# The last row tile's aggregation in four column groups, and the next layer's rows fetched and split within the layer

**Profile.** How to read it: one execution, slowest core, us unless ns; L and a number is a source line. 1 busy time by engine, 2 the same in 40 slices (tenths; PEclk the granted TensorE clock), 3 DMA queues, 4 the chain that set the end, 5 groups by cost and what they waited for, 6 DMA issues and landing times.

```text
span 2445.4 us, 34419 instructions
## 1 busy us (share of the span) xinstructions
PE 2311.5 (95%) x12804; PEld 1176.3 (48%) x12804; DVE 1418.9 (58%) x2647; ACT 563.9 (23%) x743; POOL 192.8 (8%) x304
## 2 busy tenths in 40 slices
PE   8466999998999999999998999999999998999997
PEld 4323555553555555555543555555555554444443
DVE  4695444445467777777665366666666666233332
ACT  2594222223121111111223222222222213200000
POOL 0601011100000000000000000000000000011110
PEclk9787999999999999999999999999999999999999
DMA  7394766665044444444435034444444434144342
GB/s 288 146 384 166 247 219 215 219 214 177 1 146 119 119 118 118 122 120 121 119 107 165 1 109 118 117 119 119 119 120 119 120 106 137 59 141 144 129 152 73
DMA packets 121153, 345.56 MB, mean 141 GB/s; under 512 B 22046, under 2 KB 55838, under 8 KB 103170
## 3 DMA queue, kind: packets, MB, share of 16 engines
q1 hardware_dynamic: 106306, 293.46, 37.7%
q0 software_dynamic: 14768, 51.03, 6.2%
HBM read 210.34 MB, written 76.39 MB: 117 GB/s over the span
## 4 chain that ended last, share of the span: by engine, by line
PE 82%; DVE 5%; ACT 3%; DMA 3%; issue 2%; SPq 2%; POOL 2%; DVEq 0%; ACTq 0%; POOLq 0%
PE bank L755 45%; PE bank L701 22%; PE bank L674 6%; PE bank L686 4%; PE bank L722 2%; ACT junk L819 2%; SPq L436 1%; DMA blocks<-x_turned 1%; PE bank L619 1%; DVE xT L1280 1%; POOL xn L542 1%; DVE cmax L1191 1%; DMA arow<-in_adj 1%; POOL xt L542 1%; DVE v L1115 1%
## 5 line engine op out<-in xcount | busy, mean ns | idle before, releaser
L755 PE MATMUL bank<-v,pT 128*128 128x512 f16 x5632 | 1249.1, 380 | 5.4 <-DVE pT L1135 2.9
L755 PEld LDWEIGHTS bank<-v,pT 128*128 128x128 f16 x5632 | 549.9, 98 | 634.0 <-issue 11.8
L701 PE MATMUL bank<-xT,qT 128*128 128x512 f16 (+1 forms) x3168 | 617.4, 354 | 0.5 <-DVE qT L1168 0.5
L701 PEld LDWEIGHTS bank<-xT,qT 128*128 128x128 f16 x3168 | 293.1, 98 | 312.3 <-DVE qT L1168 1.0
L674 PE MATMUL bank<-w,xT 128*128 128x512 f16 x1056 | 241.6, 390 | 27.7 <-DVE v L1115 20.8
L861 ACT ACTIVATE pT<-columns 128x1408 f16<-128x1408 f32 x80 | 110.2, 1377 | 563.1 <-DMA columns<-blocks 563.1
L901 ACT ACTIVATE arow<-arow,negmax,const 128x2708 f32<-128x2708 f32 x44 | 116.3, 2643 | 385.7 <-DVE negmax L1209 202.9
L1069 DVE STREAM_TRANSPOSE blocks<-arow 128x2688 f32<-128x2688 f32 x40 | 119.1, 2978 | 121.2 <-ACT arow L901 121.2
L1144 DVE SCALAR_TENSOR_TENSOR pT<-bank,ascale,pT 128x512 f16<-128x512 f32 x132 | 89.9, 683 | 167.0 <-ACT pT L883 166.9
L674 PEld LDWEIGHTS bank<-w,xT 128*128 128x128 f16 x1056 | 104.9, 100 | 160.4 <-issue 24.6
L1191 DVE TENSOR_REDUCE cmax<-arow 128x1 f32<-128x512 f32 (+1 forms) x264 | 158.7, 614 | 2.5
(11 more groups left out here) (175 smaller groups left out, 1276.8 us busy)
## 6 DMA issues: line engine op xcount, KB each, us to landing
arow<-in_adj SPq DMA_DIRECT2D x71, 1354.0 KB, 6.5
columns<-blocks SPq DMA_DIRECT2D x640, 88.0 KB, 2.1
turned_adjacency<-pT SPq DMA_DIRECT2D x22, 1376.0 KB, 5.6
pT<-turned_adjacency SPq DMA_DIRECT2D x22, 1376.0 KB, 5.9
x_rows<-xn POOLq DMA_DIRECT2D x66, 256.0 KB, 2.4
x_turned<-xt SPq DMA_DIRECT2D x264, 64.0 KB, 4.6
xr<-x_rows POOLq DMA_DIRECT2D x66, 256.0 KB, 3.1
blocks<-x_turned SPq DMA_DIRECT2D x66, 256.0 KB, 3.4
```

The costliest lines, as they stand in the source:

```text
L701: last = nc.tensor.matmul(b[:, 0:w], qT[:, s, qh, k, :], xT[:, xh, k, 512 * c:512 * c + w], start=(n == 0), stop=(n == 3 * KD - 1))
L755: last = nc.tensor.matmul(out_bank[s][:, :], pT[:, s, ph * TILES + k, :], v16[:, k, vh, :], start=(k == 0 and ph + vh == 0), stop=(k == TI ...
```

**Timings so far.**

| | before |
|---|---|
| time, median of 3 | 2446.54 us |
| profiled execution: its own time / its span | 2446.91 us / 2445.4 us |
| TensorE busy (x matmuls) | 2311.5 us, 95% (x12804) |
| VectorE / ScalarE busy | 1418.9 us, 58% / 563.9 us, 23% |
| chain that ended last: PE / DVE / ACT / DMA / issue | 82% / 5% / 3% / 3% / 2% |
| aggregation matmuls, busy (x) | 1249.1 us (x5632), the largest group |
| mean granted TensorE clock | 0.974 |

**Computes.**

```python
def _L0_gnn_ref(x, adj, W, b):            # layer 0
    deg = adj.sum(axis=1); dis = (deg + 1e-8) ** (-0.5)
    return ((dis[:, None] * adj * dis[None, :]) @ x) @ W.T + b
def _L1_gnn_ref(H, A, W_Q, W_K, W_V):     # layer 1; layer 2 adds A to the scores instead
    scores = (H @ W_Q) @ (H @ W_K).T * A / sqrt(512)
    return softmax(scores, axis=1) @ (H @ W_V)
def _L3_gnn_ref(x, adjacency, node_degree, W, b):   # layer 3
    pooled = a_norm @ x + x
    return relu(pooled @ W + b)
x = _layernorm(x + layer(x, adj, ...))    # four times, one after the other
```

**Modification.** The last row tile's 20 rows fill fewer than 32 columns of the array. Its 64 matmuls now load 128x32 weights each, dealt in turn to four column groups, which write four parts of 32 rows of the bank. VectorE copies the bank to `upd`, and one float32 matmul with a constant `fold` matrix adds the four parts back into the bank; in layers 0 to 2 it stands after the second projection of the next layer. The ring grows from five slots to ten, in `blocks` and `columns`. In layer 0 the fetches and splits run three tiles behind the row tiles (its loop is unrolled for it). In the attentions four splits come after the last scores, five or six between the groups of the last tile, and the rest after its update and beside the projections of the next layer.

```diff
...
 PROJECTED = TILES // 3
 SUMMED_AT = (7, 14)
 GROUPS = P // SQ
-X_RING = 5
-X_EARLY = 13
+X_RING = 10
+X_LAG = 3
+X_DONE = 11
 MOVES = 8
...
         engine.wait_ge(semaphore, value)
-def over_tiles(engine, body, first=0, end=TILES):
+def over_tiles(engine, body, first=0, end=TILES, unrolled=False):
+    if unrolled:
+        for t in range(first, end):
+            body(t, t % 2)
+        return
     for t in range(first, FIRST):
         body(t, t % 2)
     with engine.Fori(FIRST, LOOP_END - 1, 2) as t:
...
         xt = sb("xt", [P, 2, D])
         ident = sb("ident", [P, P])
         ones = sb("ones", [P, P])
+        fold = sb("fold", [P, P])
         bcol = sb("bcol", [P, 2, KD])
         colsum = sb("colsum", [P, 2 * KD])
         mhalf = sb("mhalf", [P, TILES])
...
         x_stage = [xn[:, 0, :], xn[:, 1, :], xt[:, 0, :], xt[:, 1, :]]
+        def x_arrival_slot(t):
+            r, half = t % X_RING, X_RING // 2
+            return (blocks_flat, columns_flat)[r // half][:, (r % half) * D:(r % half + 1) * D]
         def x_arrived(t):
-            return blocks_flat[:, (t % X_RING) * D:(t % X_RING + 1) * D].rearrange("p (i k n) -> p i k n", i=GROUPS, k=KD)
+            return x_arrival_slot(t).rearrange("p (i k n) -> p i k n", i=GROUPS, k=KD)
         def x_arrivals(l, t):
...
         constants_set = sem("constants_set")
         ident_zero = sem("ident_zero")
         ident_set = sem("ident_set")
+        fold_step = sem("fold_step")
+        parts_taken = sem("parts_taken")
+        parts_folded = sem("parts_folded")
         job_done = sem("job_done")
         job_taken = sem("job_taken")
         centred = sem("centred")
...
             def fetch_turned(l, t):
                 sp.wait_ge(xt_out[t % 2], per_slot(l - 1, t, t % 2, XT_OUT))
-                if t < X_RING:
+                if t >= X_RING:
+                    sp.wait_ge(x_lo_done, l * TILES + t - X_RING + 1)
+                elif l > 1:
                     for h in range(2):
-                        at_least(sp, moved[h], (l - 1) * INNER * MOVED)
-                else:
-                    sp.wait_ge(x_lo_done, l * TILES + t - X_RING + 1)
-                at = (t % X_RING) * D
-                sp.dma_start(blocks_flat[:, at:at + D], xt_dram[l - 1, t]).then_inc(x_back[t % X_RING], 16)
+                        sp.wait_ge((moved if t < X_RING // 2 else half_lo)[h], (l - 1) * INNER * (MOVED if t < X_RING // 2 else 1))
+                sp.dma_start(x_arrival_slot(t), xt_dram[l - 1, t]).then_inc(x_back[t % X_RING], 16)
             load(0, 0, 0)
             load(0, 1, 1)
...
                         move(l, t, s)
                     if not last:
                         load(l, t + 2, s)
-                    elif l < 2:
+                    elif l == 0 or l == 1 and t == LAST:
                         load(l + 1, t - LAST, s)
                     if l == 0:
+                        if t >= 2:
+                            fetch_turned(1, t - 2)
                         if not first:
                             store_turned(0, t - 1, 1 - s)
                         if not is_tail(t):
                             keep(t + 1, 1 - s)
-                    elif not (isinstance(t, int) and t < 2):
+                    elif not (isinstance(t, int) and (t < 2 or is_tail(t))):
                         store_turned(l, t - 2, s)
                     if isinstance(t, int) and t == 1:
                         sp.wait_ge(v_ready, (l + 1) * TILES)
...
                 if l == 3:
                     for t in range(2):
                         sp.wait_ge(kept[t], 16 * TILES // 2)
-                over_tiles(sp, body)
-                if l == 1:
-                    sp.wait_ge(q_ready, TILES)
-                    sp.dma_start(m16[:, :, :, :].rearrange("p h k n -> p (h k n)"), split_dram[STORED[M2]]).then_inc(m16_in, 16)
-                if l < 3:
+                over_tiles(sp, body, unrolled=l == 0)
+                if l == 0:
+                    fetch_turned(1, TILES - 2)
+                    store_turned(0, TILES - 1, 1)
+                    fetch_turned(1, TILES - 1)
+                if is_attention[l]:
                     for t in range(X_RING):
                         fetch_turned(l + 1, t)
-                    if is_attention[l]:
-                        store_turned(l, TILES - 2, 0)
+                        if t == X_RING // 2:
+                            store_turned(l, TILES - 3, 1)
+                    if l == 1:
+                        sp.wait_ge(q_ready, TILES)
+                        sp.dma_start(m16[:, :, :, :].rearrange("p h k n -> p (h k n)"), split_dram[STORED[M2]]).then_inc(m16_in, 16)
+                        load(2, 1, 1)
+                    store_turned(l, TILES - 2, 0)
                     for t in range(X_RING, TILES - 1):
                         fetch_turned(l + 1, t)
                     store_turned(l, TILES - 1, 1)
...
             pool.wait_ge(ident_zero, 1)
             nc.gpsimd.affine_select(out=ident[:, :], in_=ident[:, :], compare_op=ALU.not_equal, fill=1.0,
                                     base=0, pattern=[[-1, P]], channel_multiplier=1).then_inc(ident_set, 1)
+            nc.gpsimd.memset(fold[:, :], 0.0).then_inc(fold_step, 1)
+            for n, shift in enumerate(range(-P + SQ, P, SQ)):
+                pool.wait_ge(fold_step, n + 1)
+                nc.gpsimd.affine_select(out=fold[:, :], in_=fold[:, :], compare_op=ALU.not_equal, fill=1.0,
+                                        base=shift, pattern=[[-1, P]], channel_multiplier=1).then_inc(fold_step, 1)
             nc.gpsimd.memset(mhalf[:, :], -0.5).then_inc(constants_set, 1)
             nc.gpsimd.memset(ones[:, :], 1.0).then_inc(constants_set, 1)
             pool.wait_ge(bounds_set, 1)
...
                         for k in blocks_of(g):
                             if first and not l:
                                 pe.wait_ge(v_lo, k + 1)
-                            for ph, vh in ((0, 0), (0, 1), (1, 0)) if k < TILES - 1 else ((0, 0),):
+                            for n, (ph, vh) in enumerate(((0, 0), (0, 1), (1, 0)) if k < TILES - 1 else ((0, 0),)):
+                                if is_tail(t):
+                                    nth = 3 * k + n
+                                    c = nth % GROUPS
+                                    last = nc.tensor.matmul(out_bank[s][c * SQ:(c + 1) * SQ, :], pT[:, s, ph * TILES + k, 0:SQ],
+                                                            v16[:, k, vh, :], start=(nth < GROUPS), stop=(nth >= 3 * TILES - 2 - GROUPS))
+                                    continue
                                 last = nc.tensor.matmul(out_bank[s][:, :], pT[:, s, ph * TILES + k, :], v16[:, k, vh, :],
                                                         start=(k == 0 and ph + vh == 0), stop=(k == TILES - 1))
                     last.then_inc(used, 1)
+                def fold_parts(l):
+                    pe.wait_ge(parts_taken, l + 1)
+                    pe.wait_ge(fold_step, 2 * GROUPS)
+                    nc.tensor.matmul(out_bank[1][:, :], fold[:, :], upd[:, :], start=True, stop=True).then_inc(parts_folded, 1)
                 def rows(t, s, l=l):
                     if is_attention[l] and not is_tail(t):
...
                             project(t // 3, t // 3 % 2)
                 for t in range(0 if l else PROJECTED, TILES - 1):
                     project(t, t % 2)
+                    if l and t == 1:
+                        fold_parts(l - 1)
                 if is_attention[l]:
                     pe.wait_ge(m16_in, 16 * l)
                     query(0)
...
                 if l == 0:
                     for g in range(CHUNKS):
                         turn_group(0, 0, g)
-                over_tiles(pe, rows)
+                over_tiles(pe, rows, unrolled=l == 0)
+                if l == 3:
+                    fold_parts(3)
         @block.scalar
...
                         if is_end(t):
                             for g in range(CHUNKS):
                                 hi_of_group(t, s, g)
+                                if t and g < 3:
+                                    x_hi(2 * g + 4, l + 1)
+                                    x_hi(2 * g + 5, l + 1)
+                        if isinstance(t, int) and t == TILES - 2:
+                            for early in range(4):
+                                x_hi(early, l + 1)
                         if not is_tail(t):
                             exps(t + 1, 1 - s)
                         if isinstance(t, int) and t == TILES - 2:
...
                         copy_tail(t + 1, 1 - s)
                         for g in range(CHUNKS):
                             hi_of_group(t + 1, 1 - s, g)
+                    if l == 0 and t >= X_LAG:
+                        x_hi(t - X_LAG, 1)
                 if l == 0:
                     for t in range(TILES):
...
                         for k in blocks_of(g):
                             kept_v_hi(k)
```

(40 more changed lines are left out.)

**Effect.** Change in run time: -2.2%.

| | before | after |
|---|---|---|
| median of 6 runs | 2446.56 us (2443.01 to 2446.96) | 2392.18 us (2386.87 to 2393.62) |
| profiled execution: its own time / its span | 2446.91 / 2445.4 us | 2392.99 / 2391.4 us |
| TensorE busy | 2311.5 us | 2272.1 us |

The ratio of after to before is 0.9776, 95% interval [0.9764, 0.9789]: 54.4 us less by the medians.

The account below looks back on a forecast made before the run. TensorE was taken to bound the kernel; -17, -19 and -14.5 us at the three layer changes and -6 at the end made about -57 us, giving 2390 us, range 2380 to 2409.

Parts of the forecast that it names:

- layer 0 to 1: First layer change: -10 last tile, -7.15 wait, -2.2 slow clock, +1 fold, +1.5 remaining wait, together -17 us.
- layer 1 to 2: Second layer change: -9 last tile, -4.9 empty TensorE, -6.24 wait, -2.7, +1 fold, +3 remaining wait: -19 us.
- layer 2 to 3: Third layer change: -9 last tile, -7.38 wait, -2.1, +1 fold, +3 remaining wait, together -14.5 us.
- end of layer 3: Kernel end: 10 us partly given back to tile 20's update, copy and fold on VectorE, leaving -6 us.
- The tile in column groups: Last row tile's aggregation: about 14.0 us falls to a 3.5 us floor, 3.8 us by weight loads, with four groups parallel.
- serial groups alone: Last tile: column groups running one after another, without other losses, would give about 2427 us.
- The rival in which the groups run serially: Serial groups, four added folds and copies, feed delayed about 1 us per tile: 2450 us; chance 0.04 slower, 0.03 within 0.2%.
- The refill: TensorE's wait for the first v_low at three layer changes: 7.15, 6.24 and 7.38 us shrink to 1.5 to 3.
- Mostly without the slow clock: After the layer-change waits: reduced clock mostly gone; at the first change 4.5 us at 0.51 costs 2.2 us more.
- The fold itself: Float32 matmul adding the parts: costs about 1 us each time, estimated as four passes at 218 ns.
- The end: After layer 3's last tile: 10 us partly given back to tile 20's update, copy and fold, so -6 us.

**Why the prediction was right.**

The forecast was 2390 us (2380 to 2409); 2392.18 us were measured. The main cause of the 54.4 us is that many of the next layer's rows are already fetched and split around the end of the last aggregation: by the code the splits of 19 of the 22 tiles stand ahead of the last tile's update at the first change, those of ten at the other two. With these early fetches and splits alone the kernel took 2408.15 us where the kernel before took 2442.76, a ratio of 0.9852, about two thirds of the change's 2.24%. Its trace shows the gain at the three changes, 10.3, 15.9 and 9.6 us. Earlier fetches and earlier splits were not tried apart. The four column groups alone brought 0.24% (ratio 0.9976). The two alone sum to 1.72%; the remaining 0.52%, some 13 us, comes only when both are there.

What the two traces, one of each kernel, show between the same places (the transposes that precede the last tile, the first and the fifth projection, the first query or aggregation of the next layer), and what the forecast had:

| | forecast | measured, us |
|---|---|---|
| layer 0 to 1 | -17 | -13.1: to the first projection -11.0, then to the fifth -2.6, behind it +0.45 |
| layer 1 to 2 | -19 | -19.2: -14.1, -4.1, -1.0 |
| layer 2 to 3 | -14.5 | -10.1: -8.2, -2.6, +0.75 |
| end of layer 3 | -6 | -6.6 |
| elsewhere | 0 | -4.9 |

- **The tile in column groups: right.** A quarter of 14 us was forecast as the floor, 3.5 us, and 3.8 us by the issue rate; it took 3.64 us. Dealt to the groups in four runs of 16, the same narrow matmuls took 11.45 us and the kernel a ratio of 0.9897: running side by side is the cause, not the width. For serial groups alone 2427 us was forecast; by the ratio this kernel gives 2421. The rival in which the groups run serially and the fold and splits make the kernel slower (2450 us) fell twice: the groups run in parallel, and even in runs of 16 the kernel was 1.0% faster than before.
- **The refill: right in kind.** TensorE's wait before the fifth projection went from 7.15, 6.24 and 7.38 us to 3.71, 2.92 and 3.90, and the empty 4.9 us before the second change's first projection went. With the early fetches and splits alone no wait is left, and the clock behind each change is 1.00. What is left in the change comes with the column groups. At the second and third change it comes from the fold's place rather than from the short tile: VectorE's last update waits for the fold; with the groups in runs of 16, a tile of 11.45 us, the waits were still 2.92 and 3.91 us, and with the fold one projection earlier they fell to 0.34 and 1.31. At the first change both these kernels have a shorter wait, 2.33 and 2.65 us; with the fold earlier VectorE there waits 2.82 us for the split of the last fetched rows. So on top of the early fetches and splits the groups bring only 0.76%, some 19 us, although TensorE's last tile is 9 to 10 us shorter in each of four layers. Between the places of the table the two traces differ by 2.8, 3.3 and 0.5 us at the changes and by 6.6 us at the end, 13.2 us together.
- **"Mostly without the slow clock": the step that failed.** Behind the shorter waits the granted clock fell to 0.50, 0.55 and 0.52 for 3.5 to 5.9 us. At the first and third change that is the +0.45 and +0.75 us of the table, where 2.2 and 2.1 us less were forecast (the 4.5 us at 0.51 and 5.9 us at 0.65 of the trace before were to go). The waits were also longer at these two changes, 3.71 us instead of 1.5 and 3.90 instead of 3. At the second the wait came as forecast, 2.92 us where 3 was put, and the clock still fell to 0.55: the forecast had no row that showed the clock staying up behind a wait of that length. With the fold moved one projection earlier the second and third waits fell to 0.34 and 1.31 us and the clock stayed at 1.00, so the step also took the waits for shorter than the fold's place, after two projections, allows. The fold itself was sized rightly: about 1 us was forecast, its record is 1.02 us.
- **The end: right.** Of 10 us on TensorE 6.6 came through, because tile 20's update and normalisation on VectorE hold the copy until 2376.09, 1.8 us after the last matmul, and the copy and the fold stand before the last update.
- **What was not forecast** made good 4.9 us of the 8.1 us by which the forecast overshot at the hand-overs: 1.5 us before the last tile of layer 0, 1.75 us inside layer 2, 1.7 us in layer 3. Against the traces of the four experiments none of the three looks like an effect of the change. The last transposes of layer 0 start anywhere between 551.3 and 557.2 us in the six traces. The stretch inside layer 2 takes 663.3 to 664.4 us in five of them, that of the column groups alone with the old fetches and splits (664.4) included, and 665.9 only in the trace before. Layer 3 up to its last tile takes 292.0 us in five and 290.3 only in the trace after, the one in which the clock did not fall behind layer 3's first wait (below). So the closeness of the total is in part chance, and the sizes at the first and third change are what was off, by about 4 us each.

Why the column groups alone bring so little: there TensorE ends its last tile 10 us sooner and then sits 11.02 us before the first projection of layer 1 and 11.19 us before that of layer 2, with the DMA share at 1.00, since the fetches and splits stand where they did. Its fifth projection starts at 586.77 us, in the kernel before at 586.69. Between the places of the table its trace is 1.8 us longer at the first change, 2.7 shorter at the second and 0.3 longer at the third; only at the end of layer 3 does most of the short tile come through, 5.7 us.

**What to carry to other kernels.**

An idle edge between two stages has several limits one behind the other (here the last tile, the fetch of the next rows, the last update): sum each part by what ends last once the others are gone, and test each part alone, since the parts may be worth more together (2.24%) than apart (1.48% and 0.24%). A product with few output rows can be dealt in turn to the column groups of the array, at a quarter of the time, but its copy and fold then stand in the chain, and where the fold stands decides how long VectorE waits. A wait that becomes shorter can still cost a slow clock behind it; count on the clock's return only where a row shows it.

**What the runs showed of the hardware that was not expected.**

**The clock behind a wait.** In these traces waits of 0.34, 1.31 and 2.33 us before the fifth projection were followed by a clock of 1.00, waits of 2.65, 2.92 and 3.71 us by 0.62, 0.55 and 0.50. The 2.33 us are of the kernel with the groups in runs of 16:

```profile
578.50:583.00 4.50, 4.47 (x21) 2.08 (x22) 1.08 (x2) 0.00 (x0) 0.00 (x0) 1.00 0.46 143
```

In other traces a wait of 2.92 us was followed by 0.66 (groups in runs of 16), and the same wait of 2.18 us ahead of layer 3's first aggregation by 0.56 to 0.65 in five traces of six, the one before among them, and by 1.00 only in the one after (window, length, PE busy, clock, DMA share, GB/s; first before, then after):

```profile
2126.10:2130.00 3.90, 3.88 (x12) 0.62 0.02 4
```

```profile
2080.40:2084.00 3.60, 3.52 (x17) 1.00 0.02 5
```

So the length of a wait alone does not settle it.

**Four column groups.** One chain of 64 matmuls took about 13.8 us (64 of the 68 that run from 554.25 us to the next projection at 568.93 in the kernel with the early fetches and splits alone), in turn over four groups 3.57 us until the next projection, 3.9 times less. The Trainium skill ("TensorE: Matmul & The Clock Gate", Part 3: Packing small matmuls — row/col tiling) gives 2.38 times for three column tiles of 32 at 512 columns; the trace agrees in kind and shows more, for four. The Trainium skill ("TensorEngine Tiling (Array Packing)", Key Properties) also says that a change of tiling mode drains TensorE; the trace fits that, in the idle times of the weight loads at the two borders of the tile (0.42 us before the first of the 128x32 loads, 0.42 us before the next 128x128 load), but no run shows that the mode is their cause:

```profile
552.97 3.14 PEld L784 LDWEIGHTS bank<-v,pT 128*32 128x32 f16 x64 [0.42 <-issue]
...
556.54 4.86 PEld L700 LDWEIGHTS bank<-w,xT 128*128 128x128 f16 x24 [0.42 <-issue]
```

**Groups in runs.** Even in runs of 16 the tile took 11.45 us, 2.4 us less than one chain: at each change of group some four matmuls seem to run beside the others, as the 1.91 us for twelve show. What lets them was not tried.
